# A pre-norm decoder layer on one core: the group change of cross-attention reordered, and the stacked operands written to interleaved partitions

**Profiler page.** One profiled execution on the slowest core, in us unless ns is written; L12 is line 12 of the kernel. 1 busy time (PEld: TensorE's weight loads), 2 busy tenths in 40 slices (PEclk: granted clock), 3 DMA queues, 4 the chain that ended last, 5 costly groups with the idle time before them and its releaser, 6 DMA issues.

```text
span 1467.0 us, 22531 instructions
## 1 busy us (share of the span) xinstructions
PE 1354.5 (92%) x8377; PEld 962.5 (66%) x8377; DVE 915.4 (62%) x1612; ACT 709.9 (48%) x1589; POOL 514.9 (35%) x448
## 2 busy tenths in 40 slices
PE   6788999899989998899889898878999999999999
PEld 4555455546555555557667677656888888888887
DVE  5578556836673667667577485664664764674576
ACT  4375603550454045417657476564564454354452
POOL 2047513761476146702121121122442342342330
PEclk9999999999999999999999999999999999999999
DMA  5785555565547555265536354544510310210202
GB/s 150 143 168 131 111 99 117 95 102 109 109 74 112 106 119 121 88 200 148 148 94 185 110 141 119 131 112 157 184 62 0 115 58 1 105 69 1 101 0 101
DMA packets 95105, 157.62 MB, mean 107 GB/s; under 512 B 9942, under 2 KB 49172, under 8 KB 94996
## 3 DMA queue, kind: packets, MB, share of 16 engines
q1 hardware_dynamic: 94996, 156.17, 43.8%
HBM read 82.21 MB, written 25.17 MB: 73 GB/s over the span
## 4 chain that ended last, share of the span: by engine, by line
PE 67%; DVE 11%; DMA 9%; issue 5%; ACT 5%; SPq 2%; POOL 1%; DVEq 0%; POOLq 0%; ACTq 0%
PE bank L1032 15%; PE bank L1045 8%; PE bank L947 7%; DMA q_stack<-hi_lo 5%; PE bank L819 5%; PE bank L1058 3%; PE bank L932 3%; PE bank L775 3%; PE bank L868 3%; PE bank L853 3%; PE bank L833 2%; PE bank L905 2%; PE bank L1016 2%; PE bank L794 2%; PE bank L883 2%
## 5 line engine op out<-in xcount | busy, mean ns | idle before, releaser
L1611 POOL TENSOR_TENSOR fold<-wide 128x512 f32<-128x512 f32 x128 | 164.4, 1293 | 248.5 <-ACT wide L1113 222.3
L1113 ACT ACTIVATE wide<-bank 128x512 f32<-128x512 f32 x256 | 151.2, 597 | 145.7 <-PE bank L853 143.3
L1402 DVE TENSOR_REDUCE neg_top<-bank 128x2 f32<-128x512 f32 x256 | 170.9, 680 | 55.7 <-PE bank L833 54.3
L1665 POOL TENSOR_TENSOR v_lo<-v_all,v_hi 128x512 fp32r<-128x512 f32 (+1 forms) x88 | 124.0, 1410 | 232.4 <-ACT v_hi L1219 232.4
L853 PE MATMUL bank<-q_stack,k_stack 98*128 98x512 f32 x256 | 138.9, 543 | 2.8 <-ACT wide L1113 2.4
L1032 PE MATMUL bank<-pT_hi,v_hi 128*128 128x512 f32 x344 | 134.2, 390 | 1.5 <-POOL v_lo L1665 1.5
L1032 PE MATMUL bank<-pT_hi,v_lo 128*128 128x512 f32 x344 | 134.1, 390 | 0.0
L1032 PE MATMUL bank<-pT_lo,v_hi 128*128 128x512 f32 x344 | 133.8, 389 | 0.0
L833 PE MATMUL bank<-k_stack,q_stack 96*128 96x256 f32 x512 | 111.6, 305 | 14.8 <-DMA q_stack<-hi_lo 9.2
L1130 ACT ACTIVATE wide<-bank,neg_max 128x256 f32<-128x256 f32 x256 | 119.8, 487 | 7.3 <-DVE neg_max L1430 7.3
L833 PEld LDWEIGHTS bank<-k_stack,q_stack 96*128 96x128 f32 x512 | 93.6, 194 | 42.9 <-DMA q_stack<-hi_lo 14.1
(11 more groups left out here) (186 smaller groups left out, 3113.7 us busy)
## 6 DMA issues: line engine op xcount, KB each, us to landing
q_stack<-hi_lo SPq DMA_DIRECT2D x96, 256.0 KB, 6.0
xin<-x_scratch SPq DMA_DIRECT2D x33, 512.0 KB, 4.6
xq_stack<-xhi_lo SPq DMA_DIRECT2D x128, 128.0 KB, 2.4
x_res<-in_x SPq DMA_DIRECT2D x21, 512.0 KB, 4.3
x_scratch<-x_res SPq DMA_DIRECT2D x16, 512.0 KB, 2.7
xin<-in_ctx SPq DMA_DIRECT2D x16, 512.0 KB, 4.2
x_group<-x_scratch SPq DMA_DIRECT2D x32, 256.0 KB, 3.4
x_scratch<-x_group SPq DMA_DIRECT2D x32, 256.0 KB, 2.4
```

Source lines behind the costliest of these rows:

```text
L1113: act.activation(PT[m % PT_RING][:, :], tiles[m % 2][:, :], ACT.Exp).then_inc(sem["tile_exped"], 1)
L1402: dve.tensor_reduce(neg_top[U % 2][:, r, b, :], tops[n % 2][:, :].rearrange("p (a b) -> p a b", a=QT), AX.X, ALU.max, negate=True).then_in ...
L1611: pool.tensor_tensor(fold[f % FOLD_RING][:, :], PT[2 * f % PT_RING][:, :], PT[(2 * f + 1) % PT_RING][:, :], ALU.add).then_inc(sem["folded" ...
L1665: pool.tensor_tensor(inner_home(W, 1), inner_gu(f, n), as_f32(inner_home(W, 0)), ALU.subtract).then_inc(sem["iw_lo"], 1)
```

**Starting point.**

| | us |
|---|---|
| median of three runs | 1464.37 |
| the profiled execution | 1468.78 |
| its span | 1467.0 |
| TensorE busy | 1354.5 (92%) |
| VectorE busy | 915.4 (62%) |
| ScalarE busy | 709.9 (48%) |
| GpSimd busy | 514.9 (35%) |

**Computes.**

```python
# x, ctx: (8, 256, 1024) float32
x = x + attn(layernorm(x))          # 32 heads of 32, 8 KV heads, sign weights with channel scales
x = x + xattn(layernorm(x), ctx)    # 16 heads of 64, low-rank
x = x + ffn(layernorm(x))           # 1024 -> 256 -> 2 x 2752, silu(gate) * up -> 256 -> 1024

def xattn(Q, K):
    C_q, C_kv = Q @ Wq_d, K @ Wkv_d                     # ranks 128 and 64
    q = (C_q @ W_qk).reshape(b, n, H, 64)
    attn = softmax(einsum('bnhl,bkl->bhnk', q, C_kv) / 8)
    V = (C_kv @ Wv_u).reshape(b, nkv, H, 64)
    return einsum('bhnk,bkhd->bnhd', attn, V).reshape(b, n, H * 64)
```

**Patch.**

1. In a unit's first step behind the values, the second half of the side work (`split`, the rounding of turned rows) is put ahead of `xcopy`, not behind `evac`.
2. At a change of group, the eight parts of `lowkv` are dealt out between `lowq`, `xq` 0 and `xq` 1; the last unit's `values` follow `lowkv_out`, and its `xcopy`, `xfin` and `xfin_out` stand between the first `vup` steps. The first `norm` of the group after next goes from the start of the group into the last unit of the group before.
3. `z_turn` stands at the pairs of steps that other groups use for `turn`.
4. The DMAs that fill the query and key stacks write every third partition.

```diff
-            if finish and finish[0] and finish[0][0][0] == "xcopy":
-                order += finish.pop(0)
+            if finish and finish[0][0][0] == "xcopy":
+                order += rest + finish.pop(0)
+                rest = []
             order.append(("evac", first + n))
...
-                order += [("values", GB * unit + b) for b in range(GB)] + [("xend", unit)]
+                values = [("values", GB * unit + b) for b in range(GB)] + [("xend", unit)]
                 finish += [[("xcopy", unit)], [("xfin", unit), ("xfin_out", unit)]]
-    late = rest
-    for f in finish:
-        late = late + f
-    return order, late
+                if n < heads:
+                    order += values
+    return order + rest, values, finish
...
-            order += whole("lowq", g) + late + whole("xq", g, 0) + whole("xq", g, 1) + low_kv(g)
-        for i in range(5):
-            order += whole("vup", g, i)
+
+            low = [[("lowkv", g, c)] for c in range(KB)]
+            order += whole("lowq", g) + sum(low[0:3], []) + whole("xq", g, 0) + sum(low[3:6], []) + whole("xq", g, 1)
+            order += sum(low[6:8], []) + [("lowkv_out", g)] + values
+            vups = [whole("vup", g, i) for i in range(5)]
+            vups[0] += finish[0]
+            vups[1] += finish[1][:1]
+            vups[2] += finish[1][1:]
+        order += sum(vups, [])
...
-        if 0 < g < NG - 1:
-            lead.insert(0, [("norm", "y", g + 1, 0)])
         if g + 2 < NG:
             for j in range(3):
                 side[(5 + j) * XUH + 3].append([load(g + 2, j)])
+            side[(XPAIRS - 1) * XUH + 1] = [[("norm", "y", g + 2, 0)]]
...
-                side.setdefault(10 + 2 * i, []).append(z_turn(0, i))
+                side.setdefault((3 + i // 2) * XUH - 1 + i % 2, []).append(z_turn(0, i))
...
-        body, late = attention_order(g * XPAIRS * XUH, XPAIRS * XUH, side, lead)
+        body, values, finish = attention_order(g * XPAIRS * XUH, XPAIRS * XUH, side, lead)
         order += body
-    return order + late
+    return order + values + sum(finish, [])
...
-                        sp.dma_start(kst[a * HD:(a + 1) * HD, kt * (P // HD):(kt + 1) * (P // HD), :].bitcast(F32),
+                        sp.dma_start(kst[a:SUB:3, kt * (P // HD):(kt + 1) * (P // HD), :].bitcast(F32),
...
-                        sp.dma_start(qst[U % Q_STACKS][a * HD:(a + 1) * HD, :, :].bitcast(F32),
+                        sp.dma_start(qst[U % Q_STACKS][a:SUB:3, :, :].bitcast(F32),
```

More of the change, by code:

```diff
@@ L260, in cross_order @@
     whole = lambda *piece: [piece, (piece[0] + "_out", *piece[1:])]
-    low_kv = lambda g: [("lowkv", g, c) for c in range(KB)] + [("lowkv_out", g)]
     order = [("xg_load", 0, j) for j in range(XPAIRS)]
-    late = []
+    vups = [whole("vup", 0, i) for i in range(5)]
     for g in range(NG):
         if g:
-            order += whole("lowq", g) + late + whole("xq", g, 0) + whole("xq", g, 1) + low_kv(g)
-        for i in range(5):
-            order += whole("vup", g, i)
+            low = [[("lowkv", g, c)] for c in range(KB)]
[6 more added lines that the diff above has]
+        order += sum(vups, [])
         side = {}
```

**Outcome.** The edit saved 3.3% of the run time.

The changed kernel takes 1421.3 us (median of 4, 1412.94 to 1424.41) against 1466.1 us of the kernel before beside it: a ratio of 0.9672, with a 95% interval of 0.9631 to 0.9712. The profiled execution has a span of 1418.0 us.

What follows compares the result with a forecast made beforehand. TensorE, busy 92% of the span, was taken as the bound, its waits as the ceiling. Terms of 18.5 us in cross-attention and 4 us for the stacks made 22.5, less a quarter 16 us: 1448 us, range 1437 to 1459 us.

Steps and rivals of the forecast that it cites:

- The stacks: Query and key stack DMAs: interleaved writes land sooner than 6.0 us; 4 us of TensorE's 9.2 us of waits go.
- The rounding of turned tiles ahead of the values' copy: Cross-attention units: earlier rounding frees the turn back's bank sooner; 4 us of 15 waits, 5.8 us, go.
- The feed-forward rows' turns off the steps of the turn back: Last group of cross-attention: turns leave the turn back's steps; half the waits of 5.5 and 4.7 us go, 5 us.
- The changes of group: Three changes in cross-attention: 7 of 7.7 us of key-latent and values'-copy waits go; moving the first norm gives 2.5 us.
- A quarter off for what comes back at the restart of a group: Group restarts also wait for VectorE's copies, row maxima and last-unit scaling; a quarter off 22.5 us leaves 16 us.
- The way to a slower kernel: Every-third-partition writes land 3 us later at 11 waits: 33 us lost against some 14 gained, 1483 us; chance of slower 0.06.

**Why the direction was right and the size three times too small.**

The prediction was 1448 us, 16 us under the kernel before. It was right that waits of TensorE are the room, and that the change can only fill or move them; the terms of its sum were too small. The main cause of the outcome is that the waits at which the change aimed went almost whole, in both places where it acts, and some others with them. With the interleaved stacks alone the kernel ran 14.2 us faster, and with the new orders of cross-attention alone 34.6 us. The step that failed is the fraction taken of the listed waits: the sum was 22.5 us, 16 of it were kept, and the change brought 45. (A quarter off 22.5 leaves 16.9, not 16; that is no part of the miss.)

- **The stacks: forecast 4 us, measured 14.2.** This is the largest miss. The prediction expected shorter landings and took "a bit under half" of the 9.2 us in which matmuls waited for these DMAs. Interleaving alone brought the landing from 6.0 to 3.7 us and took away all 11 waits: the longest was 1.8 us, and the landing gained 2.3. One wait for the key stack (0.8 us) went with them. And a wait costs more than its matmul's row, by 0.26 us where the starts of the matmuls around one were compared, which makes some 13 us in all (an estimate). The interval of the measured gain is wide, 9.5 to 19.1 us; in the profile of that run self-attention is 13.9 us shorter at equal clock (half of the time at 1.2 GHz counted as lost).
- **The profiles of before and after differ by more than that in self-attention, 18.9 us.** The rest is chance. From 100 us on, TensorE was granted 1.2 GHz for 17.1 us in the profile before and for 6.8 us in the one after, which is 5.1 us of lost time less. Another run of the changed kernel had 23.9 us of it.
- **The rounding of turned tiles ahead of the values' copy: forecast 4 us, measured alone 10.4.** The prediction looked at one wait, that of the turn back (5.8 us), which went whole. It missed that ScalarE stood idle ahead of the copy until the values' matmuls were done (31.9 us in 29 copies before, 19.9 us with the rounding put ahead). The rounding fits into that gap, so the exponentials behind it come sooner too, and TensorE's waits for those, which the prediction did not name, fell by 3.4 us.
- **The feed-forward rows' turns off the steps of the turn back: forecast 5 us, measured alone 7.8.** The waits were 5.5 and 4.7 us; 1.3 us were left, and the turns' other short waits grew by 1.2 us. The mechanism was as forecast; taking half had no reason in the rows, since the four units all had the same collision.
- **The changes of group: forecast 9.5 us, measured alone 7.9 for the order and 2.5 for the earlier norm.** This term was right in size. The order's fillers removed the wait for the key latent, and about 3.5 us came back as longer waits for the query stack's DMA (2.9 to 5.2 us) and for VectorE's copy of the up-projected values (1.2 us). The earlier norm by itself did not shorten cross-attention in its profile, so where its 2.5 us lie is open.
- **A quarter off for what comes back at the restart of a group: 5.6 us.** Too much, and mostly not where the prediction saw it. It named VectorE; the 3.5 us that came back are already in the measured 7.9, and 2.3 of them are waits for a DMA. The orders together gave 34.6 us, 6.0 more than the sum of the four measured alone; in the profiles most of that is the clock in the single runs, and an interplay of the parts of up to some 3 us stays open.
- **The way to a slower kernel, writes to every third partition landing 3 us later, was the wrong way round.** They landed 2.3 us sooner. Writes to every second of the first 64 partitions land as before (6.0 us), and moving contiguous blocks about changes nothing. So either the reach of one write beyond partition 63 or its step of three makes the gain; no run parts the two. How that gives just this size is open, as is why the keys' contiguous writes landed in 8.9 us.

**What to carry to other kernels.**

A wait that a reorder or a shorter transfer removes can be worth more than the idle time in the matmul's row. For the 11 waits here that row has 9.2 us and the weight load's 14.1; comparing the starts of the matmuls around a wait, with and without it, gives the cost between the two. Where all instances of a wait have the same cause they can go together, so a fraction needs a reason in the rows. When a small operation is moved, look for an engine that idles ahead of a step (here ScalarE ahead of a copy) and put the operation there; what follows on that engine can gain as well. The rows of a stack that is filled by DMA and contracted over partitions can be laid out in any order, as long as both operands have the same. Here it cost nothing to spread each write of 32 rows over 96 partitions, and it gained 14 us; other spacings beyond partition 63 were not tried.

**What the runs showed of the hardware.**

- Three writes of 256 KB from SBUF to 32 partitions of SBUF, issued 0.65 us apart, had a median landing of 6.0 us in neighbouring partitions, 6.0 us when two of the three went to every second of the first 64, and 3.8 us at every third of 96. With every third, and nothing else changed, the same 94996 packets took 36.8% of the DMA engines' time in place of 43.8%.
- Behind the same wait of 1.51 us TensorE's granted clock fell from 2.4 to 1.2 GHz in one execution and not in another of the same kernel; sixteen matmuls then took 1.93 us in place of 1.05 us. Moving the half turn that caused this wait one step later took the kernel from 1421.7 to 1413.6 us. From 100 us to the end of self-attention, TensorE was at 1.2 GHz for 6.8 and 23.9 us in two profiled executions without this move, for none in one with it, and for 3.4 us in one that moved a turn back as well.
